# A recommender head: the last search's replacement goes behind a branch, small loads and small vector operations are regrouped, choices are read two banks at a time

## The chip, the cores and the metric

The kernel runs on one core of a Trainium2 chip. The metric is the device time of one execution in microseconds. Each core has a matrix engine (PE), a vector engine (DVE), a scalar engine (ACT), GpSimd (POOL), and a queue engine (SP) that only issues transfers; ACT and POOL issue transfers too. All engines work through their own list of instructions and wait for each other by semaphores, which this kernel sets by hand.

## The reference, cut to what matters

For each of 2048 samples a row of 64 numbers is looked up in each of 26 tables of 12500 rows, the rows and a small dense layer's output go through one more matrix, and the mean of its 256 outputs goes through a sigmoid.

```python
emb = jax.vmap(lambda tab, idx: tab[idx], in_axes=(0, 1))(tables, sparse_features)
sparse_vec = jnp.transpose(emb, (1, 0, 2)).reshape(B, NUM_TABLES * EMBED_DIM)
dense_vec = dense_features @ W_bot + b_bot
z = jnp.concatenate([sparse_vec, dense_vec], axis=1)
top = z @ W_top + b_top
out = jax.nn.sigmoid(jnp.mean(top, axis=1))
```

Indices below zero wrap round by 12500, and what is still out of range is held at the first or the last row (12499). Some tables are given indices up to 99999, so most of those samples take the table's last row.

## The kernel before, in words

The mean over the 256 outputs is taken first: the weight matrix's rows are summed into one number per table and column, so each sample needs one dot product of 64 numbers for each table, plus a dense part. 128 partitions hold 16 samples each (J = 16). The tables are treated in three ways.

**Whole tables.** Tables 0 and 2 (PAIR) and 3 and 18 (BY_VEC) are loaded whole, since nearly all of their rows are wanted. The pair is loaded in four pieces (`pair_rows`), copied by ACT into `packed` (`pack`, L494), and PE multiplies it by 64 diagonal matrices made by ACT (`make_diag` L487, `dots_of_pair` L665). Tables 3 and 18 come into the same buffers afterwards (`whole`, L394; the second of them lands later) and DVE scores them, each in two halves, with a multiply (L1036) and a sum (L1039) of 3136 numbers per partition (`score`). Then PE picks each sample's score out of the scored table: `choose(n)` for n = 0 to 3 (L706, L708; n is in the order of 3, 0, 2, 18) writes four banks of PSUM, one for each four of the 16 samples of a partition, and DVE reads a bank's maxima over 98 columns (`read_chosen`, L1063). The marks that steer a choice are made by PE (`nearness`, L659) and ACT (`mark_hot`, L481). `choose(n)` may write a bank only when the choice before it was read from there (`chosen_read`).

**One table directly.** Table 24 (DIRECT) is gathered by POOL into `got_e`, 16 gathers, and multiplied and summed by DVE (L1078, L1081).

**The rest.** For the 21 other tables only lookups that are not the last row are gathered. A partition's key list (336 keys) is searched for the eight greatest again and again: `pick` (MAX8, L863, and two or three small operations that turn keys into row addresses, L866 to L873), `take` (match-replace, L876). Rounds 0 to 2 search the partition's own keys. Then two partitions are paired by PE (L623), so that a full partition gives keys to an emptier one, and rounds 3, 4 and 5 search both lists. Round 5 (LAST_ROUND) need not be used whole: `n_slots` tells how many of its slots count, and L1004 to L1008 put aside the used keys of it for `extra_round`, a loop for more rounds that runs only if `extra > 0` (in the profiled execution the branch at L367 is not entered). POOL gathers the rows of all rounds one address at a time (L442), in order, after the 16 of `got_e`. `decode` and `decode_own` make masks from the addresses, PE and ACT fetch each row's weights by them (`turn_mask`, `select`, `keep_weights`), and DVE multiplies and sums (`add_up`, L1044 and L1046) and sorts the sums by sample (`by_item`, L1055, L1058).

**Last rows and dense part.** `last_rows` (26 rows) is turned by PE at L620; until it has, PE goes no further, and ACT's `w_scale` and `w_diag` (L530, L533) wait for it too. The wait at L619 is for six loads at once, of which `dense_sb` is the last. The products are spread over the partitions at L653, copied to `coef` (L1020) and used at L1022 to L1030.

**Order.** SP issues: `idx`, the first weight part, and after the second part has landed, `pair_rows` in four pieces with `wd_sb`, `last_rows`, `dense_sb` and `near` between them, then after `features_t` (L519) small copies and `half_sb` (L408, L409), then tables 3 and 18, each when the buffer has been packed. DVE scores in the order written at its end: score(0,0), score(0,1), score(1,0), add_up(0), read_chosen(0), score(1,1), add_up(1), read_chosen(1), add_up(2), the direct table, by_item, add_up(3), read_chosen(2), add_up(4), by_item, the branch for extra rounds, the last round's slots one by one (L1147, L1154), read_chosen(3). At the end PE adds all parts in PSUM (L747 to L754), ACT takes the sigmoid (L592), SP stores (L415). `load_slots` reads the slot count into registers of each engine (L357 to L363).

## Time and profile before

| what | value |
|---|---|
| time, median of 3 runs | 98.59 us (98.28 to 98.93) |
| time of the profiled execution | 98.64 us |
| its span in the trace | 96.8 us |
| DVE busy | 82.4 us (85%) |
| PE busy | 71.2 us (73%) |
| POOL busy | 58.3 us (60%) |
| ACT busy | 53.9 us (56%) |
| transfers | 17.53 MB, mean 181 GB/s |

A share is of the whole span. In the page's 40 slices of the span the transfer engines are at nine tenths or more in nearly every slice up to the 17th (41 us) and nearly idle from the 20th on; DVE is at nine tenths or more from 39 us to 90 us, except around 61 to 68 us. The granted clock of PE is full but for stretches near 31 to 38, 72 to 75, 79 to 82 us and the last few us. The rest of the 98.64 us (1.84 us) lies outside of the span.

### The profile page before, as it was taken

To read this page: it belongs to the slowest core of one execution; us is meant where nothing else is said; L and a number is where in the kernel's file an instruction comes from. 1 tells how busy PE (TensorE), PEld (TensorE's weight loads), DVE (VectorE), ACT (ScalarE), POOL (GpSimd) and SP (SyncE) were. 2 spreads that over 40 slices of the span, in tenths; PEclk is the share of its full clock that TensorE was granted. 3 is DMA by queue.
4 is the path that set the end of the run, shared out by engine and by line. 5 is a ranking of instruction groups with operands and counts; after the bars stand their busy time and mean duration, and the time that the engine had idled before them with its cause. 6 is when DMAs were issued, how large, how long until landed. Compare 5 with 4: busy or idle time off the path is not lost.

```text
span 96.8 us, 1254 instructions
## 1 busy us (share of the span) xinstructions
PE 71.2 (73%) x375; PEld 60.8 (63%) x375; DVE 82.4 (85%) x186; ACT 53.9 (56%) x130; POOL 58.3 (60%) x73
## 2 busy tenths in 40 slices
PE   0003295547936599999999999999799889969541
PEld 0002184225704596777999999999389669869440
DVE  6499999879999999699999999424999999999680
ACT  0468477399599991999999779130650270000000
POOL 5177777877777778777777777777777850000000
PEclk9999999999998556999999999999985975999955
DMA  2999999999979999993111111111111110000000
GB/s 32 341 341 394 410 383 382 455 392 428 439 260 475 381 428 439 393 393 85 27 25 27 26 22 21 34 27 27 27 27 27 26 22 6 0 7 0 3 0 3
DMA packets 5882, 17.53 MB, mean 181 GB/s; under 512 B 1923, under 2 KB 4035, under 8 KB 5107
## 3 DMA queue, kind: packets, MB, share of 16 engines
q1 hardware_dynamic: 2819, 14.65, 38.6%
q0 software_dynamic: 1888, 1.94, 8.8%
q10 hardware_dynamic: 1168, 0.86, 2.9%
q8 instruction: 3, 0.05, 0.2%
q14 instruction: 4, 0.03, 0.1%
HBM read 17.38 MB, written 0.01 MB: 180 GB/s over the span
## 4 chain that ended last, share of the span: by engine, by line
PE 41%; DVE 21%; DMA 15%; ACT 9%; issue 8%; SPq 3%; DVEq 1%
PE ps_s L665 26%; DMA dense_sb<-in_dense 10%; ACT packed L494 6%; DVE picked L1063 6%; PE ps_sel L640 6%; DMA hot<-in_w_top 6%; DVE rows L1036 3%; DVE got L1044 3%; DVE dots L1046 2%; PE ps_near L659 2%; PE ps_sel L708 2%; PE ps_turn L631 1%; DVE is_j L1055 1%; SPq L389 1%; DVE sum_e L1081 1%
## 5 line engine op out<-in xcount | busy, mean ns | idle before, releaser
L442 POOL DMA_INDIRECT got<-in_tables,flat x43 | 41.4, 964 | 13.1 <-issue 13.1
L665 PE MATMUL ps_s<-packed,diags 128*128 128x196 f32 x128 | 26.5, 362 | 2.0 <-issue 2.0
L665 PEld LDWEIGHTS ps_s<-packed,diags 128*128 128x128 f32 x128 | 24.2, 205 | 3.8 <-issue 2.5
L487 ACT ACTIVATE diags<-ident,w_scale 128x128 f32<-128x128 f32 x64 | 19.9, 399 | 0.0
L437 POOL DMA_INDIRECT got_e<-in_tables,flat_e x16 | 15.5, 968 | 7.0 <-issue 4.6
L1036 DVE TENSOR_TENSOR rows<-rows,ps_w 128x3136 f32<-128x3136 f32 x4 | 13.7, 3413 | 0.9 <-issue 0.9
L481 ACT ACTIVATE hot<-ps_near,full_sb 128x512 f32<-128x512 f32 x16 | 9.9, 684 | 7.5 <-PE ps_near L659 7.5
L1039 DVE TENSOR_REDUCE scores<-rows 128x49 f32<-128x3136 f32 x4 | 13.7, 3421 | 0.1
L494 ACT ACTIVATE packed<-rows 128x3136 f32<-128x3136 f32 x4 | 12.2, 3052 | 0.0
L708 PEld LDWEIGHTS ps_sel<-scores,hot 128*128 128x128 f32 x64 | 10.5, 238 | 0.1
L708 PE MATMUL ps_sel<-scores,hot 128*128 128x98 f32 x64 | 10.5, 321 | 0.0
L640 PE MATMUL ps_sel<-w_diag,is_tab_t 128*128 128x256 f32 x24 | 8.0, 468 | 1.8 <-ACT is_tab_t L499 1.8
L598 PE MATMUL ps_a<-spread_in,ones 128*128 128x128 f32 x6 | 2.4, 496 | 8.9 <-DVE spread_in L806 7.5
L592 ACT ACTIVATE prob<-ps_w 128x16 f32<-128x16 f32 x1 | 0.2, 183 | 15.4 <-PE ps_w L754 15.4
L598 PEld LDWEIGHTS ps_a<-spread_in,ones 128*128 128x128 f32 x6 | 1.5, 310 | 10.0 <-issue 7.5
L1063 DVE TENSOR_REDUCE picked<-ps_sel 128x4 f32<-128x392 f32 x8 | 4.2, 559 | 3.6 <-PE ps_sel L708 3.6
L640 PEld LDWEIGHTS ps_sel<-w_diag,is_tab_t 128*128 128x128 f32 x24 | 5.3, 238 | 3.0 <-ACT is_tab_t L499 2.5
L659 PE MATMUL ps_near<-blocks_of,half_sb 3*128 3x512 bf16 x16 | 5.1, 380 | 1.5 <-ACT hot L481 1.5
L708 PEld LDWEIGHTS ps_turn<-scores,hot 128*128 128x128 f32 x32 | 5.0, 227 | 0.0
L708 PE MATMUL ps_turn<-scores,hot 128*128 128x98 f32 x32 | 4.9, 305 | 0.0
L504 ACT ACTIVATE w_got<-ps_sel 128x512 f32<-128x512 f32 x6 | 3.6, 592 | 2.2 <-PE ps_sel L640 2.2
L509 ACT ACTIVATE diags<-hot 128x256 f32<-128x256 f32 x9 | 3.6, 403 | 1.3 <-DMA hot<-in_w_top 1.3
(187 smaller groups left out, 108.9 us busy)
## 6 DMA issues: line engine op xcount, KB each, us to landing
rows<-in_tables SPq DMA_DIRECT2D x4, 1568.0 KB, 13.2
rows<-in_tables SPq DMA_DIRECT2D x2, 3136.0 KB, 14.1
hot<-in_w_top SPq DMA_DIRECT2D x1, 896.0 KB, 7.8
hot<-in_w_top ACTq DMA_DIRECT2D x1, 768.0 KB, 5.4
got<-in_tables,flat POOLq DMA_INDIRECT x43, 2.5
half_sb<-half_const SPq DMA_DIRECT2D x1, 392.0 KB, 10.7
got_e<-in_tables,flat_e POOLq DMA_INDIRECT x16
idx<-in_sparse SPq DMA_DIRECT2D x1, 208.0 KB, 2.8
```

The source lines that it names most:

```text
L437: pool.indirect_dma_start(got_e[:, j, :], None, table_rows, bass.IndirectOffsetOnAxis(ap=flat_e[:, j:j + 1], axis=0)).then_inc(got_e_in, 16)
L442: pool.indirect_dma_start(got[:, b, s, :], None, table_rows, bass.IndirectOffsetOnAxis(ap=flat[:, b, s:s + 1], axis=0)).then_inc(landed, 16)
L481: act.activation(hot[:, n % 2, 4 * k:4 * k + 4, :], ps_near[k % 2][:, :, :], ACT.Relu, bias=bias_q).then_inc(hot_ready, 1)
L487: act.activation(diags[:, d % DIAGS, :], ident[:, :], ACT.Copy, scale=w_scale[:, d:d + 1]).then_inc(diag_made, 1)
L494: act.activation(packed[:, :, to, :].rearrange("p e c i -> p c e i"), rows[k][:, of, :].rearrange("p c (e i) -> p c e i", i=2), ACT.Copy). ...
L640: mm = pe.matmul(ps_sel[r % 2][:, k * QUADS:(k + 1) * QUADS, :], is_tab_t[:, r % 2, k, :], w_diag[:, :, :], start=True, stop=True)
L659: pe.matmul(ps_near[k % 2][:, :, :], near[32 * n:32 * n + 3, :], blocks_of[32 * n:32 * n + 3, 4 * k:4 * k + 4, :], start=True, stop=True). ...
L665: pe.matmul(ps_pair, diags[:, d % DIAGS, :], packed[:, d // 2, :, d % 2], start=d == 0, stop=d == D - 1).then_inc(diag_used, 1)
L708: mm = pe.matmul(ps_r[k][:, (j - 4 * k) * C:(j - 4 * k + 1) * C], hot[:, n % 2, j, :], scores[:, n, :], start=False, stop=j == 4 * k + 3)
L1036: v.tensor_tensor(rows[k][:, of, :], rows[k][:, of, :], ps_wide[1 + k][:, None, :].broadcast_to([P, CP, D]), ALU.mult).then_inc(vec, step. ...
L1039: v.tensor_reduce(scores[:, 3 * k, of], rows[k][:, of, :], AX.X, ALU.add).then_inc(scores_ready[3 * k], 1)
L1063: v.tensor_reduce(picked[:, n, 4 * k:4 * k + 4], ps_r[k].rearrange("p (j c) -> p j c", j=4), AX.X, ALU.max).then_inc(chosen_read, 1)
```

## The change

- DVE no longer puts the last round's keys aside on every execution: the nine operations (n_less, last_index, last_slots, in_use, left_x, no_keys, kept, taken, match-replace) move into `leave_last`, inside the branch for extra rounds.
- `pick` is only the MAX8. The operations that make row addresses are in `find_rows`, called for round 0, for rounds 1 and 2 together, and for rounds 3 to 5 together; `flat_ready` counts three steps (`FOUND`).
- `last_rows` and `wd_sb` are loaded on ACT's queue, right after its part of the weights, and have semaphores of their own; PE waits for `last_rows` alone at L620, DVE for `dense_sb` only at its use. ACT sums `wd_sb`. DVE sums two of the weight blocks rather than four, ACT eleven rather than nine.
- The copy of the coefficients to `coef` goes; its readers read PSUM.
- The four banks of the choices are two tensors of two banks. `read_chosen(n)` for n below 3 reads two banks with one instruction, `read_chosen(3)` still one bank each. `choose` waits accordingly.
- DVE's order: the direct table first, then all four scores, then the slot count into registers, read_chosen(0), add_up(0), (1), (2), by_item, read_chosen(1), and from add_up(3) on as before; read_chosen(3) comes ahead of the last round's slots. PE adds the fourth choice ahead of those slots' sums.

```diff
+FOUND = (1, 2, 2, 3, 3, 3)
...
-    W_VEC = 4
+    W_VEC = 2
...
-        ps_a = bank("ps_a", [P, 512])
         ps_s = bank("ps_s", [P, 512])
         ps_w = bank("ps_w", [P, 512])
-        ps_turn = bank("ps_turn", [P, 512])
-        ps_sel = [bank(f"ps_sel{k}", [P, SLOTS, D]) for k in range(2)]
+        ps_r = [bank(f"ps_r{h}", [P, 2, 512]) for h in range(2)]
+        ps_sel = [ps_r[0][:, k, :].rearrange("p (s d) -> p s d", s=SLOTS) for k in range(2)]
+        ps_turn = ps_r[1][:, 0, :]
+        ps_a = ps_r[1][:, 1, :]
...
-            sp.dma_start(wd_sb[:, :], w_top[T * D:T * D + D, :]).then_inc(small_in, 16)
-            sp.dma_start(last_rows[:, :], tables[:, LAST, :]).then_inc(small_in, 16)
             pair_rows(0, 1)
-            sp.dma_start(dense_sb[:, :, :], dense.rearrange("(p j) f -> p j f", p=P)).then_inc(small_in, 16)
+            sp.dma_start(dense_sb[:, :, :], dense.rearrange("(p j) f -> p j f", p=P)).then_inc(dense_in, 16)
...
-                pool.wait_ge(flat_ready, b + 1)
+                pool.wait_ge(flat_ready, FOUND[b])
...
             act.dma_start(wt_sb[:, W_FIRST:TP, :], blocks[:, W_FIRST:TP, :]).then_inc(w_rest_in, 16)
+            act.dma_start(last_rows[:, :], tables[:, LAST, :]).then_inc(last_in, 16)
+            act.dma_start(wd_sb[:, :], w_top[T * D:T * D + D, :]).then_inc(wd_in, 16)
...
             for c in range(W_VEC, W_FIRST):
                 sum_block(c)
+            act.wait_ge(wd_in, 16)
+            act.activation(unused[0:D, (TP - W_VEC) * NTOP:(TP - W_VEC + 1) * NTOP], wd_sb[:, :], ACT.Copy,
+                           accum_out=wdsum[:, :]).then_inc(wd_ready, 1)
             act.wait_ge(features_turned, 1)
...
-            pe.wait_ge(small_in, 16 * 6)
+            pe.wait_ge(last_in, 16)
             pe.transpose(ps_rows, last_rows[:, :], ident[0:T, 0:T]).then_inc(w_wide, 1)
...
-                    if at >= 4:
-                        pe.wait_ge(chosen_read, at - 3)
+                    if n:
+                        pe.wait_ge(chosen_read, 2 * n - 1 + k // 2)
...
+            pe.wait_ge(chosen_read, 3 * 2 + 4)
+            pe.matmul(ps_end, ident[:, :], picked[:, 3, :], start=False, stop=False)
             pe.wait_ge(end_ready, 2)
             pe.matmul(ps_end, goes_to[:, :], end_sum[:, :], start=False, stop=False)
             pe.wait_ge(vec_tail, tail_steps)
             pe.matmul(ps_end, ident[:, :], acc[:, 0:J], start=False, stop=False)
-            pe.matmul(ps_end, pair[:, :], acc[:, J:2 * J], start=False, stop=False)
-            pe.wait_ge(chosen_read, 16)
-            pe.matmul(ps_end, ident[:, :], picked[:, 3, :], start=False, stop=True).then_inc(logit_ready, 1)
+            pe.matmul(ps_end, pair[:, :], acc[:, J:2 * J], start=False, stop=True).then_inc(logit_ready, 1)
...
+            def find_rows(b0, b1):
+                if b0 < OWN:
+                    v.tensor_scalar(rounds(code, b0, b1), rounds(top, b0, b1), 0.0, None, ALU.max).then_inc(vec, step.up())
                 else:
-                    v.scalar_tensor_tensor(out=size[:, b, :], in0=top[:, b, :], scalar=-1.0, in1=top[:, b, :],
-                                           op0=ALU.mult, op1=ALU.max).then_inc(vec, step.up())
+                    v.scalar_tensor_tensor(out=rounds(size, b0, b1), in0=rounds(top, b0, b1), scalar=-1.0,
+                                           in1=rounds(top, b0, b1), op0=ALU.mult, op1=ALU.max).then_inc(vec, step.up())
                     v.wait_ge(vec, step.n)
-                    v.tensor_scalar(code[:, b, :], size[:, b, :], IDLE, None, ALU.min).then_inc(vec, step.up())
-                v.wait_ge(vec, step.n)
-                v.tensor_scalar(flat[:, b, :], code[:, b, :], (1 << J_SHIFT) - 1, None, ALU.bitwise_and).then_inc(flat_ready, 1)
...
             pick(0, own_keys)
+            find_rows(0, 1)
             take(0, own_keys)
...
             pick(2, own_keys)
+            find_rows(1, OWN)
             take(2, own_keys)
...
-            v.tensor_scalar(n_less_1[:, :], n_slots_f[:, :], -1.0, None, ALU.add).then_inc(vec, step.up())
             v.wait_ge(vec, step.n)
...
-            v.tensor_scalar(last_index[:, :], n_less_1[:, :], SLOTS - 1, None, ALU.bitwise_and).then_inc(vec, step.up())
...
-            v.tensor_scalar(last_slots[:, :], last_index[:, :], 1.0, None, ALU.add).then_inc(vec, step.up())
-            v.wait_ge(vec, step.n)
-            v.tensor_scalar(in_use[:, :], iota_left[:, 0:SLOTS], last_slots[:, :], 0.0, ALU.add, ALU.is_gt).then_inc(vec, step.up())
-            v.tensor_scalar(left_x[:, :], left[:, LAST_ROUND * SLOTS:], last_slots[:, :], None, ALU.subtract).then_inc(vec, step.up())
-            v.wait_ge(vec, step.n)
-            v.tensor_scalar(no_keys[:, :], in_use[:, :], -1.0, NO_KEY, ALU.add, ALU.mult).then_inc(vec, step.up())
-            v.wait_ge(small_in, 16 * 6)
-            v.tensor_reduce(wdsum[:, :], wd_sb[:, :], AX.X, ALU.add).then_inc(vec, step.up())
+            v.wait_ge(small_in, 16 * 3)
             v.tensor_reduce(bsum[:, :], btop_sb[:, :], AX.X, ALU.add).then_inc(vec, step.up())
             v.wait_ge(vec, step.n)
+            v.wait_ge(wd_ready, 1)
...
-            v.tensor_tensor(kept[:, :], top[:, LAST_ROUND, :], in_use[:, :], ALU.mult).then_inc(vec, step.up())
-            v.wait_ge(vec, step.n)
-            v.tensor_tensor(taken[:, :], kept[:, :], no_keys[:, :], ALU.add).then_inc(vec, step.up())
-            v.wait_ge(vec, step.n)
-            v.match_replace(keys_row[:, :], taken[:, :], keys_row[:, :], -NOTHING).then_inc(vec, step.up())
+            find_rows(OWN, STATIC + 1)
             decode(OWN, STATIC + 1)
...
-            v.tensor_copy(coef[:, :], ps_coef).then_inc(vec, step.up())
-            v.wait_ge(vec, step.n)
-            v.tensor_tensor(last_part[:, :, :], at_last[:, :, :], coef[:, None, 0:NC].broadcast_to([P, J, NC]),
+            v.tensor_tensor(last_part[:, :, :], at_last[:, :, :], ps_coef[:, None, 0:NC].broadcast_to([P, J, NC]),
                             ALU.mult).then_inc(vec, step.up())
-            v.tensor_tensor(dense_part[:, :, :], dense_sb[:, :, :], coef[:, None, NC:NC + NF].broadcast_to([P, J, NF]),
+            v.wait_ge(dense_in, 16)
+            v.tensor_tensor(dense_part[:, :, :], dense_sb[:, :, :], ps_coef[:, None, NC:NC + NF].broadcast_to([P, J, NF]),
...
-            extra, in_last = load_slots(v)
+            def direct():
+                v.wait_ge(got_e_in, 16 * J)
+                v.tensor_tensor(got_e[:, :, :], got_e[:, :, :], ps_wide[3][:, None, :].broadcast_to([P, J, D]),
+                                ALU.mult).then_inc(vec, step.up())
+                v.wait_ge(vec, step.n)
+                v.tensor_reduce(sum_e[:, :], got_e[:, :, :], AX.X, ALU.add).then_inc(vec, step.up())
+                v.wait_ge(vec, step.n)
+                v.tensor_tensor(own_sum[:, :], own_sum[:, :], sum_e[:, :], ALU.add).then_inc(vec, step.up())
...
             def read_chosen(n):
-                for k in range(4):
-                    v.wait_ge(chosen, 4 * n + k + 1)
-                    v.tensor_reduce(picked[:, n, 4 * k:4 * k + 4], ps_r[k].rearrange("p (j c) -> p j c", j=4),
-                                    AX.X, ALU.max).then_inc(chosen_read, 1)
+                for h in range(2):
+                    if n < 3:
+                        v.wait_ge(chosen, 4 * n + 2 * h + 2)
+                        v.tensor_reduce(picked[:, n, 8 * h:8 * h + 8], ps_r[h][:, :, 0:4 * C].rearrange("p b (j c) -> p b j c", j=4),
+                                        AX.X, ALU.max).then_inc(chosen_read, 1)
+                    else:
+                        for k in (2 * h, 2 * h + 1):
+                            v.wait_ge(chosen, 4 * n + k + 1)
+                            v.tensor_reduce(picked[:, n, 4 * k:4 * k + 4], ps_chosen[k].rearrange("p (j c) -> p j c", j=4),
+                                            AX.X, ALU.max).then_inc(chosen_read, 1)
+            direct()
             v.wait_ge(vec_in[0], 16)
             score(0, 0)
             score(0, 1)
             v.wait_ge(vec_in[1], 16)
             score(1, 0)
+            score(1, 1)
+            extra, in_last = load_slots(v)
+            read_chosen(0)
             add_up(0)
-            read_chosen(0)
-            score(1, 1)
             add_up(1)
+            add_up(2)
+            by_item(0, OWN, J, item_sum[:, :])
+            v.wait_ge(vec, step.n)
+            v.tensor_tensor(own_sum[:, :], own_sum[:, :], item_sum[:, :], ALU.add).then_inc(vec, step.up())
             read_chosen(1)
-            add_up(2)
-            v.wait_ge(got_e_in, 16 * J)
-            v.tensor_tensor(got_e[:, :, :], got_e[:, :, :], ps_wide[3][:, None, :].broadcast_to([P, J, D]),
-                            ALU.mult).then_inc(vec, step.up())
-            v.wait_ge(vec, step.n)
-            v.tensor_reduce(sum_e[:, :], got_e[:, :, :], AX.X, ALU.add).then_inc(vec, step.up())
-            v.wait_ge(vec, step.n)
-            v.tensor_tensor(own_sum[:, :], own_sum[:, :], sum_e[:, :], ALU.add).then_inc(vec, step.up())
-            by_item(0, OWN, J, item_sum[:, :])
-            v.wait_ge(vec, step.n)
-            v.tensor_tensor(own_sum[:, :], own_sum[:, :], item_sum[:, :], ALU.add).then_inc(vec, step.up())
             add_up(3)
             read_chosen(2)
             add_up(4)
...
+            def leave_last():
+                v.tensor_scalar(n_less_1[:, :], n_slots_f[:, :], -1.0, None, ALU.add).then_inc(vec_x, 1)
+                v.wait_ge(vec_x, 1)
...
+                v.match_replace(keys_row[:, :], taken[:, :], keys_row[:, :], -NOTHING).then_inc(vec_x, 1)
+                v.wait_ge(vec_x, N_LEAVE)
...
-            extra_rounds(v, extra, extra_round)
+            extra_rounds(v, extra, extra_round, leave_last)
...
+            read_chosen(3)
             v.wait_ge(w_got_ready, STATIC + 1)
             v.wait_ge(vec_tail, 1)
...
-            read_chosen(3)
```

## Rows read from the trace of the kernel before

**Rows 1.** Stretches: length, engines' busy us (instructions), PE's granted clock, transfer share, GB/s.

```profile
68.00:75.00 7.00, 6.24 (x36) 5.12 (x35) 6.96 (x3) 2.75 (x6) 5.27 (x6) 0.78 0.16 28
75.00:82.00 7.00, 6.24 (x33) 5.12 (x33) 6.90 (x11) 2.43 (x4) 3.34 (x3) 0.74 0.11 19
```

**Rows 2.** Timeline of PE: start, us, line, what, idle before and its releaser.

```profile
18.04 0.25 PE L620 MATMUL ps_w<-ident,last_rows 26*64 26x26 f32 x1 [2.12 <-DMA dense_sb<-in_dense]
...
32.65 5.42 PE L665 MATMUL ps_s<-packed,diags 128*128 128x196 f32 x16 [2.00 <-issue]
...
78.57 0.36 PE L706 MATMUL ps_sel<-half_sb,features_t 128*128 128x392 bf16 x1
...
83.47 1.03 PE L708 MATMUL ps_a<-scores,hot 128*128 128x98 f32 x8
...
92.21 0.46 PE L751 MATMUL ps_w<-acc,ident 128*128 128x16 f32 x2 [0.47 <-DVE acc L1154]
...
94.16 0.61 PE L754 MATMUL ps_w<-picked,ident 128*128 128x16 f32 x2 [1.07 <-DVE picked L1063]
```

**Rows 3.** Timeline of ACT: the last weight block summed, the pair's second and last pieces.

```profile
9.82 0.40 ACT L509 ACTIVATE diags<-hot 128x256 f32<-128x256 f32 x1
...
19.38 3.06 ACT L494 ACTIVATE packed<-rows 128x3136 f32<-128x3136 f32 x1
...
29.50 3.05 ACT L494 ACTIVATE packed<-rows 128x3136 f32<-128x3136 f32 x1
```

**Rows 4.** Timeline of DVE up to the first score.

```profile
10.91 1.21 DVE L852 TENSOR_REDUCE wsum<-hot 128x4 f32<-128x1024 f32 x1
...
19.75 0.16 DVE L940 COPY from_partner<-ps_s 128x1 f32<-128x1 f32 x1 [0.58 <-PE ps_s L623]
...
20.96 0.50 DVE L955 SCALAR_TENSOR_TENSOR key_all<-ps_s,key_base 128x336 f32<-128x336 f32 x1
...
22.84 0.14 DVE L968 TENSOR_SCALAR n_less<-n_slots_f 128x1 int32<-128x1 f32 x1
...
26.39 0.17 DVE L868 SCALAR_TENSOR_TENSOR size<-top 128x8 f32<-128x8 f32 x1
...
27.12 0.08 DVE L876 MATCH_VALUE_LOAD keys_row<-top,keys_row 128x8 f32 x1
...
32.11 0.16 DVE L1004 TENSOR_TENSOR kept<-top,in_use 128x8 f32<-128x8 f32 x1
...
33.38 0.17 DVE L906 TENSOR_SCALAR tab<-flat 128x24 f32<-128x24 uint32 x1
...
36.97 0.51 DVE L1022 TENSOR_TENSOR key_all<-at_last,coef 128x336 f32<-128x336 f32 x1
...
39.79 3.42 DVE L1036 TENSOR_TENSOR rows<-rows,ps_w 128x3136 f32<-128x3136 f32 x1 [0.94 <-issue]
```

**Rows 5.** Transfers by line: engine, count, KB, us from issue to landing.

```profile
full_sb<-full_const ACTq DMA_DIRECT2D x1, 67.0 KB, 6.0
half_sb<-half_const SPq DMA_DIRECT2D x1, 32.0 KB, 13.0
```

**Rows 6.** Landing of the whole table that L394 issues at 22.82 us.

```profile
DMA to landing us min/median/max: 15.1/15.1/15.1
```

**Rows 7.** Timeline of DVE after the scores.

```profile
79.58 1.21 DVE L1078 TENSOR_TENSOR got_e<-got_e,ps_w 128x1024 f32<-128x1024 f32 x1
...
82.29 0.56 DVE L1055 TENSOR_TENSOR is_j<-is_j,dots 128x384 f32<-128x384 f32 x1
...
83.56 0.69 DVE L1044 TENSOR_TENSOR got<-got,w_got 128x512 f32<-128x512 f32 x1
...
84.89 1.03 DVE L1063 TENSOR_REDUCE picked<-ps_sel 128x4 f32<-128x392 f32 x2
...
86.78 0.68 DVE L1044 TENSOR_TENSOR got<-got,w_got 128x512 f32<-128x512 f32 x1
...
90.61 0.23 DVE L1147 SCALAR_TENSOR_TENSOR got<-got,w_got 128x64 f32<-128x64 f32 x1
```

More of the change, by code:

```diff
@@ L231, in recommender_head @@
         prods = sb("prods", [D, NC + DC])
-        coef = sb("coef", [P, NC + DC])
         last_part = key_all
@@ L279, in recommender_head @@
         ps_feat = ps_near[1][:, :, :].rearrange("p a b -> p (a b)")[:, 0:4 * P // 2].bitcast(BF16).rearrange("p (t c) -> p t c", t=4)
-        ps_r = [x[:, 0:4 * C] for x in (
-            ps_sel[0][:, :, :].rearrange("p s d -> p (s d)"), ps_sel[1][:, :, :].rearrange("p s d -> p (s d)"),
-            ps_turn, ps_a)]
+        ps_chosen = [ps_r[k // 2][:, k % 2, 0:4 * C] for k in range(4)]
         idx_in = sem("idx_in")
@@ L287, in recommender_head @@
         small_in = sem("small_in")
+        dense_in = sem("dense_in")
+        last_in = sem("last_in")
+        wd_in = sem("wd_in")
+        wd_ready = sem("wd_ready")
+        last_turned = sem("last_turned")
         near_in = sem("near_in")
@@ L352, in recommender_head @@
         block = ctx.enter_context(nc.Block())
+        N_LEAVE = 9
         N_X = 17
@@ L363, in load_slots, with extra_rounds @@
             return extra, eng.snap(n - (extra + STATIC) * SLOTS, min_val=1, max_val=SLOTS)
-        def extra_rounds(eng, extra, one_round):
+        def extra_rounds(eng, extra, one_round, first=None):
             with eng.If(extra > 0):
+                if first:
+                    first()
                 with eng.Fori(0, MAX_ROUNDS - 1 - STATIC) as one:
@@ L461, in _ @@
             extra_rounds(pool, extra, gather_extra)
-            pool.wait_ge(flat_ready, LAST_ROUND + 1)
+            pool.wait_ge(flat_ready, FOUND[LAST_ROUND])
             gather(LAST_ROUND, 0, last_gathered[0])
@@ L884, in of @@
                     return tile[:, 0:b1, :].rearrange("p b s -> p (b s)")
-                v.wait_ge(flat_ready, b1)
+                v.wait_ge(flat_ready, FOUND[b1 - 1])
                 v.tensor_scalar(of(tab), of(flat), 1.0 / VOCAB, 0.5 / VOCAB - 0.5, ALU.mult, ALU.add).then_inc(vec, step.up())
@@ L1029, in _ @@
             v.wait_ge(vec, step.n)
-            v.scalar_tensor_tensor(out=own_sum[:, :], in0=dense_sum[:, :], scalar=coef[:, NC + NF:NC + DC], in1=last_sum[:, :],
+            v.scalar_tensor_tensor(out=own_sum[:, :], in0=dense_sum[:, :], scalar=ps_coef[:, NC + NF:NC + DC], in1=last_sum[:, :],
                                    op0=ALU.add, op1=ALU.add).then_inc(vec, step.up())
@@ L1086, in _ @@
             v.tensor_tensor(own_sum[:, :], own_sum[:, :], item_sum[:, :], ALU.add).then_inc(vec, step.up())
+            read_chosen(1)
             add_up(3)
```

34 lines of the change are left out of this document (24 added, 10 removed).

## The prediction

> **What bounds the kernel now.** I read the timeline of DVE from its end backwards, then PE's, then the chain of waits, and last the start of the kernel. From 68 us on DVE is full: 6.96 and 6.90 us busy of two stretches of 7.00 us, while PE in them runs partly at 1.2 GHz (granted clock 0.78 and 0.74) and nobody waits for it [rows 1]. Choice 2 is ready on PE at 84.50 us (83.47 + 1.03), and DVE comes to read it at 84.89, so PE is not what ends the kernel there [rows 2, 7]. Then DVE does add_up(4), by_item, the branch and the last slots, and only after them reads choice 3; PE's last addition starts at 94.16 after 1.07 us of waiting for that read [rows 2]. So the late part is a DVE chain with PE right behind it: whatever DVE saves gives time only until PE's choices become the bound.
>
> PE's choices hang on its 64 diagonal products, which start at 32.65 us, right after ACT has packed the pair's last piece (29.50 + 3.05) [rows 2, 3]. That goes back to 18.04 us, where PE ends 2.12 us of idling because the semaphore for the six small loads waits for `dense_sb`, and to DVE, which idles 0.58 us at L940 for the pairing product queued behind [rows 2, 4].
>
> **The start.** (1) `last_rows` alone is waited for, and early on ACT's queue. The nearest row is `full_sb` on the same queue, landed 6.0 us after issue [rows 5], at some 8 us; PE's wait of 2.12 us goes. (2) DVE reaches L952, whose product gates the first mask, earlier: half of the weight sum (half of 1.21 us: 0.6), one of the two small-operation sets of rounds 1 and 2 (two operations with their waits; a three-operation set takes 27.12 - 26.39 = 0.73, so I take 0.3), and 0.58 us of idling [rows 4]. Sum 1.5 us. (3) ACT: its second piece starts at 19.38, and `dense_sb`, queued just behind that piece on SP's queue, had landed at 18.0, so the piece had too; it can start 1.4 us or more earlier [rows 2, 3]. Then ACT waits for the mask, which (2) brings 1.5 us forward, and the last piece and the first product follow in the same distance. I take 1.5 us for the start of PE's products: 31.15. Bounds: 0, if a transfer holds the pair's pieces where they are, to 2.1, PE's whole wait. The two more issues on ACT's queue and the two more blocks that it sums are hidden: the last block ended at 10.2 [rows 3], now 0.8 later plus 0.4 for `wd_sb`, and features_t could start only at about 11.7 before. That cover ends if `wd_sb` lands after about 11 us (a rival below). SP passes two issues fewer; the bytes are the same. POOL's chain of 59 gathers starts from `flat_e`, which is untouched, and needs each `flat_ready` long after DVE gives it: nothing.
>
> **DVE before its scores.** Besides the 1.5 us: six of the nine operations for extra rounds, at 0.14 each without their waits, 0.8; one three-operation set in place of three, 2 x 0.73 = 1.5; kept, taken and the replacement, 33.38 - 32.11 = 1.3; the copy of the coefficients, 0.2, taken as a small operation; `wdsum` some 0.3 [rows 4]. Together 5.6 us, less some 0.3 for doubt. The loading of the slot count (0.94 us of idling ahead of the first score [rows 4]) moves behind the scores. DVE then is through at 38.85 - 5.3 = 33.5, does the direct table (82.29 - 79.58 = 2.7) [rows 7], and stands at 36.3 before table 3, which lands at 22.82 + 15.1 = 37.9 [rows 6]. Transfers are saturated from the start to that time, so I let the landing stay. So of over 6 us only 39.79 - 37.9 = 1.9 arrive; the rest becomes a wait for the transfer, and 1.6 us of error in this paragraph cost nothing.
>
> In row L1022 DVE reads `coef` from SBUF and takes 0.51 us for 336 numbers; L955 reads PSUM and takes 0.50 for as many [rows 4]. I cost the readers' move to PSUM at nothing. The Trainium skill, "VectorE: DVE Perf Modes", in its section on the TRN2 errata, has a larger fixed cost for a PSUM source than for SBUF (120 cycles against 58 at 0.96 GHz). By that the three readers lose some 0.2 us, the copy's whole gain; the trace does not agree, and behind the landing neither would show.
>
> **DVE against PE.** Four scores of two instructions of 3.42 us: 27.3 us, to 65.2; slot count 0.94, to 66.1; read_chosen(0). Four reads took 1.89 us (86.78 - 84.89) [rows 7]; two of 784 numbers I take as 1.8, bounded by 1.89 and by twice an estimate of 0.96 from L852's 1.21 for 1024 [rows 4]. That is 67.9. Three add_ups at 1.33 (84.89 - 83.56), 71.9; by_item 1.27 (83.56 - 82.29), 73.2 [rows 7]; the first half of read_chosen(1), 74.1. PE with its 1.5 us lead has ended choice 1 at about 75.0 and starts choice 2 at 77.1 (78.57 - 1.5) [rows 2]. The second half and add_up(3) are done at 77.3, and **DVE then waits for choice 2**: the bound has changed over to PE. Choice 1's banks may be written, since read_chosen(0) is over at 67.9 and choice 1 starts only at 69.1; choice 3 needs the first half of choice 2 read (about 81.9) and can follow at 83.0 without the pause of 1.0 us that PE made before.
>
> **The tail.** Choice 2 ends at 84.50 - 1.5 = 83.0; second half read, 83.9; from add_up(4) to the last slots' start 90.61 - 86.78 = 3.8, to 87.7; read_chosen(3), complete on PE at 87.1, 1.9, to 89.6; the last slots up to PE's L751 92.21 - 90.61 = 1.6, to 91.2; two pairs of small products, at 0.46 and, by L754, 0.61 less overlap: 0.9, to 92.1 [rows 2, 7]. Before, the sigmoid could start after L754, at 94.8. **Gain 2.7 us: 98.64 - 2.7 = 95.9 us.** The profiled execution is 0.05 us above the median of 98.59, so the same number stands for the median.
>
> **The rivals.**
> - *The clock of PE comes out better.* While DVE was the bound, the stretches at 1.2 GHz were hidden: (1 - 0.78) x 2 x 7 = 3.1 us and (1 - 0.74) x 2 x 7 = 3.6 us of it, worth half in time [rows 1]. Now they lie on the path. They follow pauses of PE around `nearness`, which stay, so I keep both; but they need not fall where they fell. With one, 94.2 us; with none, 92.5. For it: the pause at 84.5 before choice 3 brought none. Against: both earlier pauses brought one. The Trainium skill, "TensorE: Matmul & The Clock Gate", section "What's actually happening", has the low rate as the default that activity lifts; by that a PE with fewer pauses has fewer such stretches. Chance 0.27.
> - *The start doesn't come forward.* A transfer or ACT's other waits hold the packing. PE's choices stay, DVE's reordered tail alone pays: choice 2 at 84.5 and the same tail, gain 1.2, 97.4 us; with half of the shift 96.6. For it: transfers are saturated until about 41 us. Against: `dense_sb` shows the second piece landed at 18.0. Chance 0.17.
> - *Slower: ACT stands at `wd_sb`.* Place: the new wait ahead of features_t. Behind it ACT has the packing and w_scale, PE waits for both, SP for features_t. ACT arrives at about 11.0 us; the load is its third issue, at about 1.8. At 6.0 us it lands at 7.8 and costs nothing. At 13.0 us, what the small load among the row transfers took [rows 5], it lands at 14.8, 3.8 us late; some 0.9 is covered by the waits for the pair's pieces, so 95.9 + 2.9 = 98.8, no change. It is slower than 99.6 from a landing at 15.6 on; at the 15.1 us of the largest transfer [rows 6] it lands at 16.9 and gives 100.9. Chance 0.03 for slower, 0.03 for no change.
> - *Nothing to tell.* The start stays, and a third stretch at 1.2 GHz falls into the choices (1.7 us): 99.1. Chance 0.05, and 0.01 that it is slower still.
>
> The forecast has the rest, 0.44, with a range of its own of 95.1 to 96.5.
>
> **How the numbers follow.** About 1% (1.0 us) is what can be told from no change. Faster than 97.6: 0.44 + 0.27 + 0.17 = 0.88. Within: 0.08. Slower: 0.04. The range leaves out the case without any stretch at 1.2 GHz and what lies above the second rival: 93.9 to 97.5.
>
> **What would show it.** Right: PE's first diagonal product near 31.2; DVE idle before L1036 for the transfer's landing at about 37.9; no wait at L620; DVE idle between add_up(3) and read_chosen(2), 3 us and more; choice 3 straight behind choice 2; the last product after the last slots, not after a read. Wrong: ACT idle at the `wd_sb` sum or ahead of the pair's second piece beyond 18.0; DVE busy without a gap from 38 us to the end; PE's granted clock in 68 to 82 us other than one half for two stretches; two-bank reads longer than 0.97 us.

## The result: 93.31 us, 5.4 us faster, and below the range

The changed kernel took 93.31 us (median of four: 93.1, 93.23, 93.4, 96.25), the kernel before beside it 98.75 us (98.28 to 98.93). The ratio is 0.945, between 0.940 and 0.950, so it is faster. Forecast were 95.9 us and a range of 93.9 to 97.5. The ratios leave out executions that lie over 1.5% above a kernel's fastest, the 96.25 here, though they return below as a group of their own. The profiled execution took 93.23 us, 91.4 us of it in the trace.

First the page of the changed kernel: busy time by engine, the slices of DVE and of PE's granted clock, and the chain that ended last by engine.

```profile
PE 68.2 (75%) x375; PEld 57.5 (63%) x375; DVE 77.8 (85%) x160; ACT 54.8 (60%) x136; POOL 58.2 (64%) x73
...
DVE  6498999999999998699999999999779993488850
...
PEclk9999999999995555899999999999999999999985
...
PE 57%; DMA 18%; ACT 11%; DVE 6%; issue 4%; SPq 1%; DVEq 0%
```

DVE has the same share of a shorter span, but only 6% of the chain; PE has 57%. DVE's slices now have a hole at 75 to 80 us, in a part where before it was full. And the clock row has one low stretch, at the start, besides the last few us, where before there were three.

PE's timeline (start, us, line, what, idle before and its releaser), to be held against [rows 2]:

```profile
15.63 0.25 PE L632 MATMUL ps_w<-ident,last_rows 26*64 26x26 f32 x1
...
27.75 2.08 PE L652 MATMUL ps_r<-w_diag,is_tab_t 128*128 128x256 f32 x4 [2.80 <-ACT is_tab_t L507]
...
31.24 5.57 PE L677 MATMUL ps_s<-packed,diags 128*128 128x196 f32 x16 [0.84 <-issue]
...
62.48 0.33 PE L718 MATMUL ps_r<-half_sb,features_t 128*128 128x392 bf16 x1
...
68.76 0.38 PE L671 MATMUL ps_near<-blocks_of,half_sb 3*128 3x512 bf16 x1 [0.56 <-ACT hot L489]
69.33 0.39 PE L671 MATMUL ps_near<-blocks_of,half_sb 3*128 3x512 bf16 x1 [0.19 <-ACT hot L489]
...
70.86 1.03 PE L720 MATMUL ps_r<-scores,hot 128*128 128x98 f32 x8
...
76.12 1.03 PE L720 MATMUL ps_r<-scores,hot 128*128 128x98 f32 x8
77.15 1.03 PE L720 MATMUL ps_r<-scores,hot 128*128 128x98 f32 x8
...
79.22 1.03 PE L720 MATMUL ps_r<-scores,hot 128*128 128x98 f32 x8
80.08 0.33 PE L718 MATMUL ps_r<-half_sb,features_t 128*128 128x392 bf16 x1
...
88.42 0.52 PE L765 MATMUL ps_w<-acc,ident 128*128 128x16 f32 x2 [0.64 <-DVE acc L1190]
```

`last_rows` is turned without a wait, the diagonal products start at 31.24, and choice 3 starts at 80.08 straight behind choice 2. The pauses before choices 1 and 2 are there (0.56 and 0.19 us before each), yet every bank of these choices takes 1.03 us. Before, with the same pauses, two banks of each took 1.73 to 1.84 us:

```profile
69.74 0.38 PE L659 MATMUL ps_near<-blocks_of,half_sb 3*128 3x512 bf16 x1 [0.56 <-ACT hot L481]
...
71.85 1.78 PE L708 MATMUL ps_sel<-scores,hot 128*128 128x98 f32 x8
...
73.75 1.79 PE L708 MATMUL ps_turn<-scores,hot 128*128 128x98 f32 x8
...
78.74 1.84 PE L708 MATMUL ps_sel<-scores,hot 128*128 128x98 f32 x8
...
80.70 1.73 PE L708 MATMUL ps_sel<-scores,hot 128*128 128x98 f32 x8
```

DVE's timeline, against [rows 4, 7]:

```profile
31.85 0.50 DVE L1029 TENSOR_TENSOR key_all<-at_last,ps_w 128x336 f32<-128x336 f32 x1
...
36.13 0.18 DVE L1064 TENSOR_TENSOR own_sum<-own_sum,sum_e 128x16 f32<-128x16 f32 x1
37.43 3.42 DVE L1044 TENSOR_TENSOR rows<-rows,ps_w 128x3136 f32<-128x3136 f32 x1 [1.12 <-DMA rows<-in_tables]
...
61.23 3.42 DVE L1047 TENSOR_REDUCE scores<-rows 128x49 f32<-128x3136 f32 x1
64.74 0.97 DVE L1081 TENSOR_REDUCE picked<-ps_r 128x8 f32<-128x784 f32 x1
66.80 0.97 DVE L1081 TENSOR_REDUCE picked<-ps_r 128x8 f32<-128x784 f32 x1 [1.09 <-PE ps_r L720]
...
72.95 0.17 DVE L1103 TENSOR_TENSOR own_sum<-own_sum,item_sum 128x16 f32<-128x16 f32 x1
73.04 1.92 DVE L1081 TENSOR_REDUCE picked<-ps_r 128x8 f32<-128x784 f32 x2
...
78.22 0.97 DVE L1081 TENSOR_REDUCE picked<-ps_r 128x8 f32<-128x784 f32 x1 [1.94 <-PE ps_r L720]
80.28 0.97 DVE L1081 TENSOR_REDUCE picked<-ps_r 128x8 f32<-128x784 f32 x1 [1.09 <-PE ps_r L720]
...
88.10 0.27 DVE L1190 SCALAR_TENSOR_TENSOR acc<-is_j,last_dots,acc 128x32 f32<-128x32 f32 x1
```

DVE stands at the landing of table 3 at 36.3 us, scores without a gap to 64.65, and waits for PE's choice 2 for 1.94 and 1.09 us. The bound has changed over to PE, as forecast; only PE is earlier than forecast there.

**Where the forecast and the profiled execution part.** The forecast had choice 2 at 77.1 to 83.0 and the sigmoid at 92.1; it ran at 75.94 to 80.2, and the sigmoid started at 89.40. So choice 2 ended 2.8 us early, and from there to the sigmoid 9.2 us passed where 9.1 were forecast. The 2.8 us are the two stretches at 1.2 GHz that did not come (choices 1 and 2 took 5.9 us each before, 4.3 each now: 3.3 us) less 0.5 us by which the choices started late (62.48 for 61.97).

### The profile page after: what moved, and what is told of

The parts are those of the page before. It is cut to its first block, busy times and chain, and to the rows that moved or that the text cites. A ratio compares the mean times of both kernels' runs of the same rounds, so it can differ in the third digit from the quotient of the medians.

```text
span 91.4 us, 1235 instructions
## 1 busy us (share of the span) xinstructions
PE 68.2 (75%) x375; PEld 57.5 (63%) x375; DVE 77.8 (85%) x160; ACT 54.8 (60%) x136; POOL 58.2 (64%) x73
## 3 DMA queue, kind: packets, MB, share of 16 engines
q0 software_dynamic: 1888, 1.94, 8.6%
## 4 chain that ended last, share of the span: by engine, by line
PE 57%; DMA 18%; ACT 11%; DVE 6%; issue 4%; SPq 1%; DVEq 0%
PE ps_s L677 28%; DMA rows<-in_tables 12%; PE ps_r L720 11%; PE ps_r L652 7%; ACT packed L502 7%; DMA hot<-in_w_top 6%; PE ps_near L671 4%; ACT hot L489 3%; PE ps_r L718 2%; DVE picked L1086 2%; PE ps_r L643 1%; DVE is_j L1071 1%; DVE dots L1054 1%; DVE acc L1074 1%; DVE got L1052 1%
## 5 line engine op out<-in xcount | busy, mean ns | idle before, releaser
L720 PEld LDWEIGHTS ps_r<-scores,hot 128*128 128x128 f32 x128 | 16.4, 192 | 0.1
L720 PE MATMUL ps_r<-scores,hot 128*128 128x98 f32 x128 | 16.5, 272 | 0.0
L652 PE MATMUL ps_r<-w_diag,is_tab_t 128*128 128x256 f32 x24 | 8.1, 469 | 2.8 <-ACT is_tab_t L507 2.8
L610 PE MATMUL ps_r<-spread_in,ones 128*128 128x128 f32 x6 | 2.4, 496 | 9.9 <-DVE spread_in L818 7.4
L1081 DVE TENSOR_REDUCE picked<-ps_r 128x8 f32<-128x784 f32 x6 | 5.8, 973 | 4.2 <-PE ps_r L720 4.1
L610 PEld LDWEIGHTS ps_r<-spread_in,ones 128*128 128x128 f32 x6 | 1.5, 310 | 10.9 <-issue 7.4
L652 PEld LDWEIGHTS ps_r<-w_diag,is_tab_t 128*128 128x128 f32 x24 | 5.3, 236 | 3.8 <-ACT is_tab_t L507 3.2
L718 PE MATMUL ps_r<-half_sb,features_t 128*128 128x392 bf16 x16 | 5.3, 330 | 0.0
L512 ACT ACTIVATE w_got<-ps_r 128x512 f32<-128x512 f32 x6 | 3.6, 595 | 2.2 <-PE ps_r L652 2.1
L518 ACT ACTIVATE w_got<-hot 128x256 f32<-128x256 f32 x11 | 4.4, 401 | 0.7 <-DMA hot<-in_w_top 0.7
```

The costliest lines, as they stand in the source:

```text
L652: mm = pe.matmul(ps_sel[r % 2][:, k * QUADS:(k + 1) * QUADS, :], is_tab_t[:, r % 2, k, :], w_diag[:, :, :], start=True, stop=True)
L718: pe.matmul(ps_chosen[k], features_t[:, n, :], far[:, 4 * k:4 * k + 4, :], start=True, stop=False)
L720: mm = pe.matmul(ps_chosen[k][:, (j - 4 * k) * C:(j - 4 * k + 1) * C], hot[:, n % 2, j, :], scores[:, n, :], start=False, stop=j == 4 * k + 3)
```

## The experiments

A stretch is here a run of PE's work at 1.2 GHz, the lower of its two clock levels. The theory under test: DVE's new order moves the bound to PE, and from then on each stretch at 1.2 GHz in the choices is paid in full; that these stretches mostly do not come is what the forecast missed. The rivals: the gain beyond the forecast comes from DVE (the operations removed, the read moved in the tail), or from the early loads.

**The changed kernel again, unchanged (e1).**

> The changed kernel unchanged, for more executions of it. Theory A (PE carries the path through choices 1 and 2, and what was mis-sized is the granted clock there): the time depends on how many stretches at 1.2 GHz fall into the choices. With none about 93.2 us, with one about 94.9, with two about 96.5 (each 1.6 to 1.8 us), so the executions fall into groups this far apart, and the mean granted clock of a slower one is lower. Theory B (the excess gain came from DVE's order and fewer operations, PE's clock does not matter): all executions within 0.5 us of 93.2.

Measured: ratio 0.953 (0.944 to 0.961). The six executions here and the four above, with their mean granted clock:

```
us      92.98 93.1  93.19 93.20 93.23 93.4  94.0  | 96.25 96.68 97.5
clock   .928  .928  .983  .985  .928  .967  .934  | .911  .911  .883
```

There are two groups, with nothing between 94.0 and 96.25, where the expectation had put executions with one stretch (94.9), and the upper one has the three lowest clocks. It lies where the forecast was made (95.9, its own range up to 96.5; two of the three are 0.2 and 1.0 us above that). Of ten executions, three are of it.

**Spare products in PE's pauses (e2, e3, e12, and e4 on the kernel before).** A spare product multiplies `ident` by itself into the idle bank `ps_s`; nobody reads it.

```diff
+            def spare(times, cols):
+                for _ in range(times):
+                    pe.matmul(ps_s[:, 0:cols], ident[:, :], ident[:, 0:cols], start=True, stop=True)
...
# e2, e12, and e4: before choices 1 and 2
             for k in range(4):
+                if k == 2:
+                    pe.wait_ge(scores_ready[2], 1)
+                    spare(2, P)
+                if k == 3:
+                    spare(1, C)
                 nearness(2, k)
...
# e3, e12: in the waits at the start
             select(1)
+            pe.wait_ge(partner_read, 1)
+            spare(9, P)
             select(2)
...
+            spare(5, P)
             dots_of_pair(0, 8)
```

The two added waits make sure that `ps_s` is free. The edit puts two products of 128 columns and one of 98 into each place ahead of a choice.

> The changed kernel with three spare 128-column products in each of the two pauses of PE before choices 1 and 2. They fit in the pauses (0.56 and 0.19 us), so they should cost 0 to 0.2 us when the clock is full anyway. Theory A, with the pauses as what lets the clock fall: no execution near 96; all at 93.1 to 93.6, clock 1.00 from 62 to 84 us. If the pauses are not what counts: the same mixture of groups as the kernel without them. Theory B: all at 93.2 in both.

> The changed kernel with fourteen spare products where PE waits for ACT at 25 to 31 us. Theory A: the stretch at 1.2 GHz from 27.5 to 37.3 us goes or shortens; 5.57 us for the first eight diagonal products become 3.1 to 4, choices start 1.5 to 3 us earlier (59.5 to 61), and the end comes forward by what DVE and the gathers leave: DVE's scores end at 64.6, so 0.5 to 2 us, 91.2 to 92.7. Theory B (DVE sets the end): 93.2, unchanged.

> The kernel before with the same spare products in the same two pauses. Both theories: with DVE full from 68 us on, nothing is gained although PE's clock may be full in the choices: ratio 0.997 to 1.005 against the kernel before. If it gained 1 us or more, DVE was not the bound before, and the forecast's reading of the late part would be wrong.

> The changed kernel with spare products both at 25 to 31 us and in the two pauses before choices 1 and 2. Theory A: both gains hold together and the slow group is gone: choices start near 60, choices 1 and 2 run at full clock, bound by DVE's scores (64.6) and the reads: 90.5 to 92.0, all executions within 1 us. If spare products don't hold the clock: a mixture up to 94 to 96.

| kernel | executions, us | ratio to the kernel before |
|---|---|---|
| e2, pauses, changed kernel | 92.42 to 93.49 (6) | 0.949 (0.942 to 0.955) |
| e3, start, changed kernel | 92.04 to 92.5 (4), 93.88, 94.24 | 0.942 (0.934 to 0.950) |
| e12, both, changed kernel | 90.92 to 91.22 (6) | 0.925 (0.920 to 0.930) |
| e4, pauses, kernel before | 97.3 to 99.29 (10) | 1.001 (0.996 to 1.006) |

e4 first, in stretches of 7 us as in [rows 1] (length, busy us of PE, its weight loads, DVE, ACT and POOL, granted clock, transfer share, GB/s):

```profile
68.00:75.00 7.00, 7.00 (x54) 5.79 (x52) 6.92 (x3) 2.89 (x6) 5.37 (x6) 1.00 0.15 28
75.00:82.00 7.00, 6.80 (x50) 5.44 (x48) 6.89 (x11) 2.55 (x4) 2.83 (x3) 1.00 0.10 19
```

The clock is full in both where it was 0.78 and 0.74, DVE is as full as before, and the time does not move. So in the kernel before the two stretches cost nothing. In the changed kernel the same spare products (e2) leave the faster group where it was and bring no execution of the slower one, 0 of 6. By itself that is weak: with 3 in 10, six without one come about 1 time in 8. With e8, e9 and e10 below, kernels in the new order with unfilled pauses have it in 9 of 26 executions, and e2 and e12 with filled ones in 0 of 12; at 9 in 26 that comes less than 1 time in 100.

e3's trace, then e12's, PE:

```profile
67.31 1.74 PE L727 MATMUL ps_r<-scores,hot 128*128 128x98 f32 x8
69.17 1.84 PE L727 MATMUL ps_r<-scores,hot 128*128 128x98 f32 x8
71.01 1.03 PE L727 MATMUL ps_r<-scores,hot 128*128 128x98 f32 x8
```

```profile
31.23 3.00 PE L683 MATMUL ps_s<-packed,diags 128*128 128x196 f32 x16 [0.71 <-issue]
...
59.98 1.03 PE L727 MATMUL ps_r<-scores,hot 128*128 128x98 f32 x8
...
67.33 1.03 PE L727 MATMUL ps_r<-scores,hot 128*128 128x98 f32 x8
```

```profile
62.00:83.00 21.00, 20.29 (x158) 17.72 (x156) 18.09 (x25) 5.44 (x10) 13.31 (x14) 1.00 0.13 24
```

With the start filled, the first eight diagonal dimensions take 3.00 us instead of 5.57, and the choices begin at 59.8 us. In e3 a stretch then falls into choice 1 in the profiled execution. With both filled (e12) the clock is full over all choices and the six executions lie within 0.3 us, at a median of 91.04 us: 2.3 us under the changed kernel (2.0 by the ratios), and the fastest kernel here. It is that kernel with 20 spare products. By its price e3's times read as e12 plus one stretch (92.0 to 92.5) and plus two (93.9 and 94.2); of these only the one stretch was seen, in the profile of the 92.13.

**More work on PE in choice 1 (e5, e6).** Eight spare products of 128 columns after its second bank, in the changed kernel (e5) and in the kernel before (e6). This asks who the bound is.

```diff
+                    if at == 5:
+                        pe.wait_ge(scores_ready[2], 1)
...
                     mm.then_inc(chosen, 1)
+                    if at == 5:
+                        spare(8, P)
```

> The changed kernel with eight spare 128-column products (about 1.8 us at full clock) on PE in the middle of choice 1. Theory A (PE carries the path up to choice 2): the whole of it arrives at the end: 93.2 + 1.8 = 95.0, read_chosen(1) and (2) wait longer. Theory B (DVE carries it): DVE waits 1.94 us for choice 2 in the profile anyway only if A holds; by B at most 0.3 us arrives, 93.5.

> The kernel before with the same eight spare products at the same place. DVE is full there and comes to the last bank of choice 1 only 1.4 us after PE has ended it even in a slow stretch: of 1.8 us, 0 to 0.8 us arrives (98.5 to 99.3), against 1.8 us in the changed kernel. If 1.8 us arrives here too, PE was the bound before as well and the forecast's first part is wrong.

e5 took 97.37 us (96.71 to 97.56), ratio 0.989 (0.983 to 0.995): 4 us over the changed kernel. e6 took 99.05 us, ratio 1.008 (1.004 to 1.012): 0.5 us over the kernel before in the medians and 0.8 by the ratio. The spare products in e5, and DVE's waits there:

```profile
72.19 2.63 PE L669 MATMUL ps_s<-ident 128*128 128x128 f32 x16
```

```profile
76.93 0.97 DVE L1089 TENSOR_REDUCE picked<-ps_r 128x8 f32<-128x784 f32 x1 [3.43 <-PE ps_r L726]
...
81.71 0.97 DVE L1089 TENSOR_REDUCE picked<-ps_r 128x8 f32<-128x784 f32 x1 [2.49 <-PE ps_r L726]
...
84.86 0.97 DVE L1089 TENSOR_REDUCE picked<-ps_r 128x8 f32<-128x784 f32 x1 [2.18 <-PE ps_r L726]
```

The expectation had 1.8 us for the products; they took 2.6 us (3.01 in e6), and e5's trace has stretches at 1.2 GHz in choices 1 and 2 besides (granted clock 0.76 in 70 to 77 and in 77 to 84 us). The second pair of banks of choice 2 is read at 84.86 us for 80.28, 4.6 us later: 2.5 for the products, 1.0 and 1.6 for the two stretches, less 0.5 by which the choices started earlier. All of it reaches DVE, as the three waits shown, and 4.3 us of it the profiled execution's time (97.5 for 93.23). In the kernel before, 3.0 us of the same work give 0.5 to 0.8. PE's lateness is paid after the change and mostly hidden before it.

**DVE's order taken back (e7), and alone (e8).**

```diff
# e7, changed kernel with the old order
-            direct()
+            extra, in_last = load_slots(v)
...
             score(1, 0)
-            score(1, 1)
-            extra, in_last = load_slots(v)
-            read_chosen(0)
             add_up(0)
+            read_chosen(0)
+            score(1, 1)
             add_up(1)
+            read_chosen(1)
             add_up(2)
+            direct()
...
-            read_chosen(1)
             add_up(3)
```

e8 is the reverse edit on the kernel before, with nothing else of the change.

> The changed kernel with DVE's order of before from the first score to add_up(3) (direct table late, read_chosen(0) ahead of the fourth score, the slot count ahead of the scores); all else changed. Theory A': the order is most of the gain. DVE again stands before read_chosen(0) for PE (choice 0 ends at 66.8) with the fourth score still to do: 66.8 + 0.9 + 6.8 + 1.3 + 1.9 + 1.3 + 2.7 + 1.3 + 1.3 + 1.8 + 3.8 = 89.6 at the slots, 97.5 to 98.1 in all, and then PE's clock is hidden again. Theory C (the early loads and fewer operations are most of it): 94 to 95.

> The kernel before with the changed kernel's DVE order alone (direct table first, four scores, slot count, read_chosen(0), three add_ups, by_item, read_chosen(1)). By the timeline of before: scores from 41.5 to 68.7, and the end 1.8 us earlier (96.8) with two stretches at 1.2 GHz in the choices, up to 3.5 us earlier (95.1) with none. Theory C: under 0.7 us gained, since the choices come no earlier.

e7: 97.03 us (96.41 to 97.89), ratio 0.984 (0.975 to 0.992). e8: 94.52 us (94.23, 94.49, 94.55, 97.07), ratio 0.962 (0.954 to 0.971). Without the order 3.7 of the 5.4 us are gone; the order alone brings 3.7 by the ratio (2.9 to 4.5). Both lie below what was expected, e7 by 0.5 us and e8 by 0.6 us from the case without stretches, and that points two ways: by e7 the order is worth a little less than was expected of it, by e8 a little more. What the old order costs, in the DVE of the kernel before and of e7, and then the first wait for PE in e8:

```profile
64.69 0.57 DVE L1063 TENSOR_REDUCE picked<-ps_sel 128x4 f32<-128x392 f32 x1 [3.13 <-PE ps_sel L708]
```

```profile
64.18 0.97 DVE L1081 TENSOR_REDUCE picked<-ps_r 128x8 f32<-128x784 f32 x1 [5.10 <-PE ps_r L720]
```

```profile
79.93 0.57 DVE L1061 TENSOR_REDUCE picked<-ps_sel 128x4 f32<-128x392 f32 x1 [0.41 <-PE ps_sel L708]
```

In the old order DVE stands 5.10 us at the first choice (3.13 in the kernel before) with a score and the direct table still to do; in e8 it scores through and meets PE only in choice 2. PE's low clock is hidden again in e7: in its profiled execution choices 1 and 2 took 5.9 and 7.4 us, 4.7 more than in the changed kernel, and DVE reads both without a wait. The fourth execution of e8, 2.5 us up at a mean clock of 0.914 against 0.934 to 0.937, reads as the slower group again; for it the order is worth some 1.5 us, and the 3.7 are those of the other three. e8's trace has no stretch in the choices.

**The rest of the change, part by part (e9, e10, e11).** e9 puts the nine operations for extra rounds back on every execution of the changed kernel. e10 reads choice 3 after the last slots again, and PE adds it last. e11 is the kernel before with `last_rows` and `wd_sb` early on ACT's queue and PE waiting for `last_rows` alone.

```diff
# e9; six more of the nine go back further up
             find_rows(OWN, STATIC + 1)
+            v.tensor_tensor(kept[:, :], top[:, LAST_ROUND, :], in_use[:, :], ALU.mult).then_inc(vec, step.up())
...
+            v.match_replace(keys_row[:, :], taken[:, :], keys_row[:, :], -NOTHING).then_inc(vec, step.up())
# e10
-            read_chosen(3)
             v.wait_ge(w_got_ready, STATIC + 1)
...
             if_more(v, in_last, add_last)
+            read_chosen(3)
# e11, on the kernel before
-            pe.wait_ge(small_in, 16 * 6)
+            pe.wait_ge(last_in, 16)
             pe.transpose(ps_rows, last_rows[:, :], ident[0:T, 0:T]).then_inc(w_wide, 1)
```

> The changed kernel with the nine operations for extra rounds done on every execution again, where they stood before. They take DVE about 2.4 us ahead of the first score (six with their waits 1.2, three 1.2), and DVE now waits 1.1 us for table 3's landing; it stands 2.1 us ahead of PE at read_chosen(0). Theory A: nothing or nearly nothing arrives, 93.0 to 93.6 with a full clock. Theory C (fewer operations are the gain): 95.0 to 95.6.

> The changed kernel with read_chosen(3) after the last round's slots again, and PE's product of it last. DVE does the same work in either order (1.9 us of reads, 1.5 us of slots); after the last event PE has one pair of products rather than two: 0.1 to 0.4 us faster than the changed kernel, 92.9 to 93.1 with a full clock. The rival, that the moved read is part of the gain (PE's wait of 1.07 us at L754 gone): 1.0 us slower, 94.2.

> The kernel before with only last_rows and wd_sb moved to ACT's queue and PE waiting for last_rows alone. By the forecast PE's wait of 2.12 us goes, but the mask's chain on DVE gains only its 0.58 us of idling, so packing and the first diagonal product come 0.6 to 1.0 us earlier (31.7 to 32.1), and since DVE waited 3.1 us for choice 0 the end follows: 97.5 to 97.9 against 98.5. If the loads' place were worth nothing: 98.5.

| kernel | executions, us | ratio to the kernel before |
|---|---|---|
| e9 | 93.22, 93.27, 93.64, 93.66, then 96.28, 96.48 | 0.948 (0.942 to 0.955) |
| e10 | 92.96, 93.19, 93.38, then 95.87, 96.27, 96.33 | 0.946 (0.938 to 0.954) |
| e11 | 96.93 to 98.19 (10), median 97.82 | 0.996 (0.991 to 1.000) |

The mean clock of e9's and e10's upper executions is 0.911 or 0.912, of the lower ones 0.929 and above. e9 in its profile:

```profile
38.51 3.42 DVE L1057 TENSOR_TENSOR rows<-rows,ps_w 128x3136 f32<-128x3136 f32 x1
...
74.71 0.98 DVE L1094 TENSOR_REDUCE picked<-ps_r 128x8 f32<-128x784 f32 x1 [0.99 <-PE ps_r L720]
...
78.94 0.97 DVE L1094 TENSOR_REDUCE picked<-ps_r 128x8 f32<-128x784 f32 x1 [1.94 <-PE ps_r L720]
```

The nine operations make DVE 1.1 us later at its first score (38.51 for 37.43, the wait for the landing gone), and it still waits for PE in choices 1 and 2. This execution of e9 differs in its clock as well. It has one stretch, in choice 1, without which the wait of 0.99 us would not be there, and its choices started at 61.56, 0.9 us earlier than the changed kernel's:

```profile
68.91 1.62 PE L720 MATMUL ps_r<-scores,hot 128*128 128x98 f32 x8
...
70.65 1.87 PE L720 MATMUL ps_r<-scores,hot 128*128 128x98 f32 x8
```

So the lower group is not free of stretches. Between the medians of the lower groups, 93.46 and 93.20, taking the nine operations out is worth 0.3 us, within their spread. Moving the read of choice 3 is worth nothing that shows. The early loads alone bring 0.4 us, and the interval's upper end is no gain at all.

## Why the prediction was wrong

- **DVE before the scores: right.** Through own_sum at 33.7 us (forecast 33.5), direct table done at 36.3 (36.3), landing at 37.4 (37.9). That much of what is saved there turns into a wait for the landing is what e7 and e9 show: without the direct table ahead DVE stands 3.42 us before its first score (e7), and 2.3 us of operations put back there make that score only 1.1 us later (e9). The readers moved to PSUM cost nothing, as forecast: L1029 takes 0.50 us where SBUF took 0.51 [rows 4]. By the Trainium skill, "VectorE: DVE Perf Modes", in its section on the TRN2 errata, they would lose some 0.2 us, an estimate from its cycle figures; the trace does not agree.
- **The start: right in what starts when, too good by 0.5 us at the choices.** PE's first diagonal product came at 31.24 (31.15), by way of the pairing product at 15.81, DVE's first reader of it at 18.40 without idle, and ACT's last piece at 28.06. But the stretch at 1.2 GHz now begins at some 27.5 us, ahead of `select(2)`, and not at 31; the choices came 1.0 us earlier than before, not 1.5.
- **The slot count: over-sized.** 0.94 us of idling was forecast between the last score and the first read; 0.09 us is there. The 0.85 us saved gave nothing, as DVE then waited 1.09 us for PE's second pair of banks, and the add_ups began at 67.69 (67.9).
- **DVE against PE, and the tail: right.** by_item ended at 73.0 (73.2), DVE waited for choice 2, 1.94 us before its first pair of banks (3.6 by the forecast's own times, PE being 2.8 us earlier than there) and 1.09 before its second, choice 3 came without a pause, and the tail took 9.2 us (9.1). Two-bank reads took 0.97 us. That choice 3's read was moved forward brought nothing that shows (e10; its expectation of 0.1 to 0.4 us the other way did not come either): the last product waits for DVE either way.
- **The step that failed: "They follow pauses of PE around `nearness`, which stay, so I keep both."** The term was 3.4 us of PE's time in choices 1 and 2. The pauses stayed, to the hundredth (0.56 and 0.19 us), and the stretches did not: 0 us in the profiled executions of the changed kernel and of e1, and two stretches in at most three of ten executions by the times. e5 shows that PE's time in the choices is on the path, so their absence arrives in full. The rival "the clock comes out better" was the case, with none of the two stretches; it was priced at 92.5 us, had a chance of 0.27 together with the case of one stretch, and the range was cut above it. The measured 93.2 is its 92.5, with the 0.5 us of the start, 0.1 us because both stretches had been priced at 3.4 us and were 3.3, and 0.1 us of the tail. "Both earlier pauses brought one" was one execution's evidence for something that differs between executions of the same kernel. The Trainium skill, "TensorE: Matmul & The Clock Gate", section "What's actually happening", says that where the clock changes varies from run to run; the changed kernel's ten executions, with mean clocks from 0.883 to 0.985 and times in two groups, fit that.
- **The slower rival** (ACT at `wd_sb`) did not come: the sum over it ran at 11.74 us without a wait.

The gain of 5.4 us is then the order of DVE's work, 3.7 us (with its interval of 2.9 to 4.5), in that it lets DVE run through while PE catches up; some 0.4 us for the early loads alone, which may be nothing; and about 1.3 us of the other parts and of parts that only work together, which were not told apart. What made it exceed the forecast is PE's clock.

**Open.** What decides in an execution whether the clock falls in the choices was not found; the pauses are alike. In the kept traces one thing goes with it, the clock at the start. Stretches of the changed kernel, then of e9 (length, busy us of PE, its weight loads, DVE, ACT and POOL, granted clock, transfer share, GB/s):

```profile
24.00:42.00 18.00, 14.36 (x50) 10.48 (x50) 16.30 (x32) 15.66 (x30) 13.73 (x15) 0.72 1.03 420
60.00:86.00 26.00, 23.70 (x182) 21.14 (x180) 20.74 (x28) 5.92 (x12) 14.58 (x15) 1.00 0.11 22
```

```profile
24.00:42.00 18.00, 14.60 (x57) 11.13 (x56) 17.32 (x38) 16.61 (x32) 13.73 (x15) 0.81 1.03 412
60.00:86.00 26.00, 23.77 (x172) 21.28 (x171) 20.92 (x26) 5.92 (x12) 15.34 (x15) 0.93 0.11 21
```

The changed kernel, e8 and e10 have 0.72 from 24 to 42 us and no stretch in the choices. The kernel before, e5, e6, e7, e9 and e11, with the same unfilled pauses, have 0.81 there and one or two stretches in the choices; e3, with 1.00, has one. In e1 the record says 1.00 there, but its products took as long as the changed kernel's, and it has none. That the one brings the other was not tested.

No trace of an execution of the changed kernel's upper group exists. That this group has two stretches more is inferred from its distance (3 us), from e5 and from e12, in which it is gone, and from the mean clock. An execution at 0.911 loses 94.4 x 0.089 = 8.4 us of full clock, the profiled one 91.4 x 0.072 = 6.6, so 1.8 us more are lost. Two stretches in the choices (0.87 in 60 to 86 us in the kernel before) take 26 x 0.13 = 3.4 us and a start at 0.81 in place of 0.72 gives back 18 x 0.09 = 1.6, which makes 1.8 too. By the same count the execution at 94.0 us (clock 0.934) is like e9's of 93.64 (0.932), with one stretch behind a better start.

## What to carry to other kernels

When a change takes the work off one engine, the next engine's rate enters the sum, and for PE that rate is not a constant: count its stretches at the lower clock as cases, each with a chance, and let the range reach over all of them; a trace of one execution is one draw. A stretch that is hidden today tells nothing of its price tomorrow. Once PE is the bound, spare products in its short waits can be worth more than further trimming of the other engines (here 2.3 us, and a spread of 0.3 us instead of 4.5), while the small operations removed ahead of a transfer that lands later were worth 0.3 us at most.

## What the runs showed of the hardware

- In e1's profiled execution the clock record is full (1.00) from 28 to 38 us, and yet the first eight diagonal dimensions took as long as at the low clock; in e12 the same took 3.00 us. Where the record and the durations differ, the durations decide. e1:

```profile
31.26 5.56 PE L677 MATMUL ps_s<-packed,diags 128*128 128x196 f32 x16 [0.84 <-issue]
```

- A stretch at 1.2 GHz may come elsewhere when it is taken away in one place: with the start filled but not the pauses (e3), the profiled execution has one in choice 1; in e4, with the pauses filled, one came in choice 3 behind a pause of 4.00 us, where nothing waited for it. These are single executions.
- The slot count's load into DVE's registers, 0.94 us of idling ahead of the scores before, showed 0.09 us behind them. It may run beside the last sum; that was not tested.
